# V's weight fold ahead of the first products, modulation in two parts, gate rows ahead of the scores, q's update one unit later

**Trace summary.** The page is one execution under the profiler, slowest core; times in us unless marked ns, Lnnn a source line. Parts: engine busy times, 40 slices in busy tenths (PEclk is TensorE's granted clock), DMA queues, the critical chain, the costliest instruction groups (busy, mean ns, idle before and its releaser), DMA issues.

```text
span 319.5 us, 5223 instructions
## 1 busy us (share of the span) xinstructions
PE 314.3 (98%) x2020; PEld 283.4 (89%) x2020; DVE 214.5 (67%) x415; ACT 157.5 (49%) x266; POOL 107.6 (34%) x131
## 2 busy tenths in 40 slices
PE   8999999999999999999999999999999999999996
PEld 6778989888999998898899888888999899899895
DVE  4786789887454769877743789897664675752531
ACT  2475565554243437717922486545622244950930
POOL 4521854253356546145011141240022233603311
PEclk9999999999999999999999999999999999999999
DMA  7920020700000000000000000000000000001001
GB/s 221 376 63 1 0 68 1 265 0 0 3 0 2 0 3 0 2 33 33 3 33 33 2 1 2 0 0 2 0 2 0 2 0 2 0 4 49 16 8 61
DMA packets 8025, 10.31 MB, mean 32 GB/s; under 512 B 704, under 2 KB 6592, under 8 KB 8000
## 3 DMA queue, kind: packets, MB, share of 16 engines
q1 hardware_dynamic: 8000, 9.98, 9.5%
HBM read 7.35 MB, written 2.10 MB: 30 GB/s over the span
## 4 chain that ended last, share of the span: by engine, by line
PE 87%; DVE 8%; ACT 3%; issue 1%; DVEq 0%
PE a_ps L190 13%; PE a_ps L189 13%; PE a_ps L188 13%; PE s_ps L188 11%; PE s_ps L190 11%; PE s_ps L189 11%; PE t_ps L1096 7%; DVE nmax L750 2%; PE t_ps L1023 2%; PE s_ps L938 2%; DVE k_lo L720 1%; PE s_ps L919 1%; ACT ht_hi L482 1%; DVE th L732 1%; DVE q_hi L718 1%
## 5 line engine op out<-in xcount | busy, mean ns | idle before, releaser
L514 ACT ACTIVATE pt_hi<-t_ps 128x512 fp32r<-128x512 f32 x64 | 34.9, 596 | 67.7 <-PE t_ps L1096 67.6
L750 DVE TENSOR_REDUCE nmax<-s_ps 128x1 f32<-128x1024 f32 x32 | 39.0, 1219 | 14.9 <-PE s_ps L190 14.8
L524 ACT ACTIVATE prob<-s_ps,nmax 128x1024 f32<-128x1024 f32 x32 | 35.8, 1118 | 13.2 <-DVE nmax L750 13.0
L744 DVE TENSOR_TENSOR pt_lo<-t_ps,pt_hi 128x512 fp32r<-128x512 f32 x64 | 40.9, 680 | 1.3 <-ACT pt_hi L514 1.3
L188 PE MATMUL s_ps<-k_hi,q_hi 128*128 128x512 f32 x96 | 38.4, 400 | 0.2 <-DVE k_lo L671 0.2
L190 PE MATMUL s_ps<-k_hi,q_lo 128*128 128x512 f32 x96 | 37.7, 393 | 0.0
L189 PE MATMUL s_ps<-k_lo,q_hi 128*128 128x512 f32 x96 | 37.5, 391 | 0.0
L344 POOL TENSOR_SCALAR prob<-prob,rinv 128x1024 f32<-128x1024 f32 x16 | 17.9, 1123 | 58.1 <-DVE rinv L754 58.1
L188 PE MATMUL a_ps<-v_hi,pt_hi 128*128 128x256 f32 x128 | 36.8, 288 | 0.0
L188 PE MATMUL a_ps<-w_hi,pt_hi 128*128 128x256 f32 x128 | 36.4, 284 | 0.0
L189 PE MATMUL a_ps<-w_lo,pt_hi 128*128 128x256 f32 x128 | 36.2, 283 | 0.0
(11 more groups left out here) (150 smaller groups left out, 760.0 us busy)
## 6 DMA issues: line engine op xcount, KB each, us to landing
w_raw<-w_t SPq DMA_DIRECT2D x2, 1024.0 KB, 6.3
out<-x_all SPq DMA_DIRECT2D x16, 128.0 KB, 1.7
x_all<-x SPq DMA_DIRECT2D x4, 256.0 KB, 4.8
wmod_raw<-wmod SPq DMA_DIRECT2D x1, 1024.0 KB, 8.2
x_all<-x SPq DMA_DIRECT2D x2, 512.0 KB, 9.7
wmod_raw<-wmod SPq DMA_DIRECT2D x1, 512.0 KB, 4.4
wattn_raw<-w_attn SPq DMA_DIRECT2D x1, 512.0 KB, 5.6
gates<-h SPq DMA_DIRECT2D x4, 128.0 KB, 2.5
```

The lines of the kernel that those rows point to most:

```text
L514: A(pt_hi[:, (u // 2) % 2, 4 * g:4 * g + 4, (u % 2) * P:(u % 2 + 1) * P], t_bank(b, "p", 2 * u + g)[:, :].rearrange("p (t n) -> p t n", n= ...
L524: A(prob[:, u % 3, :], s_ps[u % 2][:, :], ACT.Exp, bias=nmax[:, u:u + 1], accum_out=rsum[:, u:u + 1]).then_inc(exp_ready, 1)
L744: V.tensor_tensor(pt_lo[dst], t_bank(b, "p", 2 * u + g)[:, :].rearrange("p (t n) -> p t n", n=P), f(pt_hi[dst]), ALU.subtract).then_inc(pt ...
L750: V.tensor_reduce(nmax[:, u:u + 1], s_ps[u % 2][:, :], AX.X, ALU.max, negate=True).then_inc(nmax_ready, 1)
```

**Timings so far.**

| what | value |
|---|---|
| median of 3 runs | 323.59 us (321.91 to 323.62) |
| profiled execution, own time | 321.28 us |
| its span in the profile | 319.5 us |
| PE (matmul) busy | 314.3 us, 98% |
| PEld (weight load) busy | 283.4 us, 89% |
| DVE (VectorE) busy | 214.5 us, 67% |
| ACT (ScalarE) busy | 157.5 us, 49% |
| POOL (GpSimd) busy | 107.6 us, 34% |
| chain that ended last | PE 87%, DVE 8%, ACT 3%, issue 1% |
| granted TensorE clock | full in all 40 slices |

**Task.**

```python
mod = (silu(c) @ wmod).reshape(2, 6, 1, -1)
sa, ca, ga, sb, cb, gb = (mod[:, i] for i in range(6))
ga = (2 * (ga >= 0) - 1) * maximum(abs(ga), 0.25)      # gb in the same way
h = layernorm(x) * (1 + ca) + sa
Q, K, V = split(h @ c_attn_w + c_attn_b, 3)
A0 = softmax(Q[:, :, :128] @ K[:, :, :128].T * 0.25)
cam = tanh((A0 @ V[:, :, :128]) * cam_gate) @ K[:, :, :128].T
A = softmax(Q @ K.T * 0.25 + cam * (0.25 * layer_weight))
x = x + ga * ((A @ V) @ c_proj_w + c_proj_b)
h = layernorm(x) * (1 + cb) + sb
x = x + gb * (gelu(h @ proj1.T + b1) @ proj2.T + b2)
```

**Patch.**

- TensorE starts with `modulate_and_transpose`: the modulation's columns for the second 128 features (shift and scale) go to one PSUM bank and those for the first 128 to another, mixed with the transposes. Each modulation product now has 64 moving columns, 32 repeats of the 2 columns of the two batches, of which 2 are read. Two warm-up products after the transposes are gone; `fold_projection` stands there instead of within `first_half`.
- VectorE reads each part of the modulation from PSUM with two independent instructions (copy of the shift, scale plus 1) in place of a copy and an addition on the copied tile.
- For batch 0, ScalarE makes the high half of feature block 1, VectorE that of feature block 0 straight from PSUM, and ScalarE makes the full-precision h, which VectorE did before. Transposes of the second half run with block 1 first.
- `gate_rows` stands right after the second half's products, ahead of the first scores; the fourth value tile stands ahead of the second half; the gates' rectification is spread over three places on GpSimd.
- The first scores wait for k's low half for each 512 keys apart.
- `q_update` moves one unit later on VectorE.

```diff
 TensorE:
-            def modulation(n):
...
-                for v in range(4):
+            def modulation(n, parts):
+                for v in parts:
+                    o = mod_bank(n, v % 2)
                     w, col = (wmod1_raw, v * P) if n == 0 else (wmod2_raw, E + v * P)
                     for k in range(EC):
-                        last = M(o[:, :, v], w[:, k, col:col + P], sct[:, k, :], start=k == 0, stop=k == EC - 1)
-                last.then_inc((mod1_psum, mod2_psum)[n], 1)
+                        last = M(o[:, v * MOD_N:(v + 1) * MOD_N], w[:, k, col:col + P],
+                                 sct[:, k, :].rearrange("p (a b) -> p a b", a=1).to_broadcast([P, MOD_N // B, B]),
+                                 start=k == 0, stop=k == EC - 1)
+                return last
...
+            def modulate_and_transpose():
+                pe.wait_ge(wmod1_in, 16)
+                pe.wait_ge(sct_ready, 1)
+                modulation(0, (1, 3)).then_inc(mod1_psum, 1)
+                pe.wait_ge(ident_ready, 1)
+                pair_transpose(0, 1)
+                modulation(0, (0,))
+                pair_transpose(1, 1)
+                modulation(0, (2,)).then_inc(mod1_psum, 1)
+                pair_transpose(0, 0)
+                pair_transpose(1, 0)
...
             def first_half():
...
-                fold_projection()
...
             def second_half():
-                pe.wait_ge(mod_copied, 1)
+                pe.wait_ge(mod_ready, 2)
...
                 for k in (1, 0):
+                    low_high(3, k)
+                for k in (1, 0):
                     high_low(2, k)
-                for k in (1, 0):
-                    low_high(3, k)
...
             def scores(b, u):
-                if u == 0:
-                    wait(pe, qklo_ready, b, 3)
...
                 for g in range(2):
+                    if u == 0:
+                        wait(pe, qklo_ready, b, 2 + g)
...
             warm_up(6)
-            modulation(0)
-            pe.wait_ge(ident_ready, 1)
-            pair_transpose(0)
-            pair_transpose(1)
-            warm_up(2)
+            modulate_and_transpose()
+            fold_projection()
             first_half()
             first_value()
             v_project(0, 1)
+            v_project(0, 2)
+            h_transpose(0, 3)
             h_transpose(0, 2)
-            h_transpose(0, 3)
-            v_project(0, 2)
+            v_project(0, 3)
             for b in range(B):
                 if b == 0:
                     second_half()
-                    v_project(0, 3)
+                    gate_rows()
 VectorE:
-            def h_full(r):
...
-                V.tensor_scalar(h32[:, c, :], t_bank(0, "h", r)[:, :], modc[:, 0, c + 2:c + 3], modc[:, 0, c:c + 1],
-                                ALU.mult, ALU.add).then_inc(h32_ready, 1)
+            def h_high_dve(r):
...
+                V.tensor_scalar(ht_hi[:, c, n], t_bank(0, "h", r)[:, :], modc[:, 0, c + 2:c + 3], modc[:, 0, c:c + 1],
+                                ALU.mult, ALU.add).then_inc(hhi_dve, 1)
...
+            def mod_part(src, dst, scale, shift):
+                V.tensor_copy(dst[:, :, shift], src[:, :, shift])
+                V.tensor_scalar(dst[:, :, scale], src[:, :, scale], 1.0, None, ALU.add).then_inc(mod_ready, 1)
...
             pair_norm(0, 1)
-            mod_columns(0)
-            h_full(0)
-            h_full(1)
+            mod_columns_first(1)
+            mod_columns_first(0)
+            h_high_dve(0)
             h_low(1)
             h_low(0)
...
             pair_norm(1, 0)
+            v_low(0, 0)
             pair_norm(1, 1)
-            qk_low(0)
-            v_low(0, 0)
-            h_full(2)
-            h_full(3)
+            v_low(0, 1)
+            h_high_dve(2)
+            v_low(0, 2)
             h_low(3)
             h_low(2)
-            v_low(0, 1)
-            v_low(0, 2)
+            qk_low(0)
             qk_low(1)
+            v_low(0, 3)
...
                     if s < UNITS:
                         row_recip(b, s)
+                    for kind, k in fillers(b, s - 1):
+                        if kind == "ctx":
+                            q_update(b, k)
...
-                            if kind == "ctx":
-                                q_update(b, k)
 ScalarE:
             h_high(1)
-            h_high(0)
+            h_full(1)
+            h_full(0)
             wqk_high(1)
...
             h_high(3)
-            h_high(2)
-            v_high(0, 1)
-            v_high(0, 2)
+            h_full(3)
+            h_full(2)
+            v_high(0, 3)
```

More of the change, by code:

```diff
@@ L122, in adaln_block_kernel @@
         const_ready, ident_ready, bias_ready, lw_ready, exps_ready, plus1_ready, recip_ready, sct_ready, silu_ready, \
-            mod1_psum, mod2_psum, mod_copied, mod_ready, gate_psum, gate_copied, gates_spread, gate_abs, gate_sign, gate_floor, \
+            mod1_psum, mod2_psum, mod_ready, gate_psum, gate_copied, gates_spread, gate_abs, gate_sign, gate_floor, \
             wvp_psum, row_psum, row_added, const_other, consts_ready, wqk_hi_ready, wqk_lo_ready, \
@@ L126, in adaln_block_kernel @@
                 sem(n) for n in ("const_ready", "ident_ready", "bias_ready", "lw_ready", "exps_ready", "plus1_ready",
-                                 "recip_ready", "sct_ready", "silu_ready", "mod1_psum", "mod2_psum", "mod_copied",
+                                 "recip_ready", "sct_ready", "silu_ready", "mod1_psum", "mod2_psum",
                                  "mod_ready", "gate_psum", "gate_copied", "gates_spread", "gate_abs", "gate_sign", "gate_floor",
@@ L133, in adaln_block_kernel @@
         per = {}
+        hhi_act, hhi_dve, hfull = (sem(n) for n in ("hhi_act", "hhi_dve", "hfull"))
         def lsem(name, n):
@@ L143, in adaln_block_kernel @@
         ht_psum = lsem("ht_psum", 8)
-        h32_ready = lsem("h32_ready", 8)
-        hhi_ready = lsem("hhi_ready", 8)
+        h32_ready, hhi_ready = sem("h32_ready"), sem("hhi_ready")
         hlo_ready = lsem("hlo_ready", 8)
@@ L190, in mm3, with h_count, first_t @@
             return nc.tensor.matmul(o, st_lo, mv_hi, start=False, stop=last)
+        def h_count(b, r):
+            assert b or r >= 4
+            return 8 * b + r - 3
+        def first_t(r):
+            return {1: 1, 0: 2, 3: 3, 2: 4}[r]
         def fillers(b, s):
-            prep = {0: [("gate", 0)], 1: [("mod", 1)], 2: [("row", 0)]} if b == 0 else {}
+            prep = {1: [("mod", 1)], 2: [("row", 0)]} if b == 0 else {}
             work = {0: [("v", 3)] if b else [], 1: [("v", 4)], 2: [("v", 5)], 3: [("v", 6), ("qk", 4)], 4: [("v", 7), ("qk", 5)],
@@ L205, in adaln_block_kernel @@
             A_JOBS += [(b, "v", t) for t in range(3 if b else TH)]
+            A_JOBS += [(b, "gate", 0)] if b == 0 else []
             for s in range(UNITS):
@@ L217, in adaln_block_kernel @@
             T_JOBS += [(b, "p", n) for n in range(2 * UNITS)] + [(b, "h", r) for r in range(4, 8)]
-        T_READ_OUT = {"h": h32_ready, "p": ptlo_ready, "mod": mod_copied}
+        T_READ_OUT = {"p": ptlo_ready}
         def a_bank(b, kind, k):
@@ L233, in read_out, with mod_bank, mod_psum @@
                 return hlo_ready, k // 2 * 2 + 2
+            if kind == "h":
+                return h32_ready, h_count(b, k)
+            if kind == "mod":
+                return mod_ready, 3
             s = signals[kind]
             return s, b * per.get(s, 0) + k + 1
+        MOD_N = 64
+        def mod_bank(n, c):
+            return t_bank(0, "mod", 1) if n else (a_ps[1][:, :], s_bank(3))[c]
+        def mod_psum(n, c):
+            return mod_bank(n, c)[:, 0:4 * MOD_N].rearrange("p (v a b) -> p a b v", b=B, v=4)[:, 0, :, :]
         def gelu_of(n):
@@ L374, in ffn_const, with gate_magnitude @@
                 G.tensor_tensor(xt, xt, consts[:, b, 1, :], ALU.add).then_inc(x2c_ready, 1)
-            def floor_gates():
+            def gate_magnitude():
                 pool.wait_ge(gate_copied, 1)
@@ L381, in floor_gates, with floor_magnitude, gate_with_sign @@
                 G.tensor_tensor(gate_own, gate_own, gate_sgn, ALU.mult).then_inc(gate_abs, 1)
+            def floor_magnitude():
                 pool.wait_ge(gate_abs, 1)
                 G.tensor_scalar(gate_own, gate_own, 4.0, 0.5, ALU.mult, ALU.max).then_inc(gate_floor, 1)
+            def gate_with_sign():
                 pool.wait_ge(gate_floor, 1)
@@ L410, in _ @@
             wqk_low(1)
+            gate_magnitude()
             for b in range(B):
@@ L414, in _ @@
                         divide_by_sum(b, s)
+                    if b == 0 and s == 0:
+                        floor_magnitude()
                     if b == 0 and s == 1:
-                        floor_gates()
+                        gate_with_sign()
                     if b == 0 and s == 4:
@@ L468, in affine @@
                     act.wait_ge(hlo_ready, b * 8 + r - 1)
-                act.wait_ge(mod_ready, 1 + r // 4)
```

(95 more changed lines are left out.)

1 line of the change is left out of this document (added).

**Estimate beforehand.** TensorE was taken to bound the kernel, busy for 98% of the span. Terms 0.9 + 0.24 + 0.29 - 0.2 gave about 1.2 us, perhaps 1.8; from 323.59 us, with runs down to 321.91, it predicted 321.9 us, range 320.2 to 323.6.

**Effect.** Run time went down by 1.5%.

| what | before | after |
|---|---|---|
| median | 323.61 us (4 runs, 321.91 to 324.38) | 318.01 us (4 runs, 317.88 to 318.12) |
| ratio to before | | 0.9849, 95% interval 0.9812 to 0.9886 |
| profiled execution, own time | 321.28 us | 317.94 us |
| its span | 319.5 us | 316.1 us |
| PE busy | 314.3 us | 311.3 us |

The two profiled executions differ by only 3.4 us. So there are two things to explain: 3.4 us inside the profiles, and about 2.2 us outside them.

The account below looks back on a forecast made before the run.

Parts of the forecast that it names:

- the clock was full in all slices: Whole kernel: TensorE busy for 98% of the span, at the full granted clock in all forty slices.
- 64 moving columns cost about nothing: Modulation products: the 64 moving columns cost about nothing, as the weight loads set the pace.
- The head, predicted 1.2 us: First 28 us: 0.9 + 0.24 + 0.29 - 0.2, about 1.2 us saved, perhaps up to 1.8.
- the fold in place of the warm-up: At about 10.0 us the fold of V's weights replaces 1.03 us of warm-up products: about 0.9 us off the path.
- idle time 0.24: TensorE's idle time between 10.03 and 16.00 us goes, as two engines make h's halves in parallel: 0.24 us.
- a new wait on VectorE: VectorE must clear the first value tiles between two normalisations: some 0.2 us given back.
- The second half and the gate rows: Between 20.00 and 24.94 us, reordered second half and gate rows as filler should remove most of 0.29 us idle time.
- q's update, predicted nothing: The later q update frees VectorE from waits that TensorE hardly feels: nothing for the total.
- The counter-case: Gate rows delay first softmax, late q update a score unit per batch; head's gain lost, about 325 us; slower 0.07.

**Why the prediction had the direction right and the size wrong.**

The kernel went from 323.61 to 318.01 us, 5.6 us less. The forecast was 321.9 us, in 320.2 to 323.6: its terms added up to 1.2 us, and it took 1.7, since one run of the kernel before had reached 321.91. The gain is made up of three effects: about 2.2 us of granted clock, 2.4 us in the first 34 us of the kernel, and 1.0 us from q's later update. The first and the third were put at nothing, and one term of the second was four times too small.

- **The granted clock, about 2.2 us of the median; missed.** The prediction said that the clock was full in all slices and that 64 moving columns cost about nothing. The cost is right (at full clock nothing moves: with 64 columns alone put into the kernel before, the first transposes of probabilities, behind both modulations, start at 33.93 us against 33.92). But the profile of before shows one of the rare executions at full clock. Of 57 further executions of the kernel before, 48 ran with a lower mean clock and took 1.3 us (27 of them) or 3.0 us (21 of them) more by their medians. In a trace that caught this (of the kernel before with nothing but q's update one unit later), the granted clock is 0.50 from about 9.5 to 12.9 us, right behind the modulation's 2-column products, while the row of busy time says 100%. With nothing but 64 columns put into the kernel before, ten of ten executions stayed at full clock and the median fell by 0.41% (interval 0.15% to 0.68%). With 2 columns put back into the changed kernel, 7 of 10 executions lost clock, and with 2 columns in the first modulation alone 9 of 10, where the changed kernel lost it in none of 8. So going from 2 to 64 moving columns in the first modulation is shown to be what keeps the clock up in most executions. The size of 2.2 us is what is left of 5.6 us after the 3.4 us at full clock; the clock of the four first executions of the kernel before is not on record, but their times (321.91, 323.59, 323.62 and 324.38 us) fit one at the middle clock and three at the lowest. The step that failed is "the 64 moving columns cost about nothing", which priced the instruction and left out what it does to the clock. The sign was there to read: the runs of before span 321.91 to 323.62 us, the profiled one took 321.28.
- **The head, predicted 1.2 us, measured 2.38 us at full clock.** Along TensorE's order the lead is 1.46 us at the first value product. At the start of the second half's products it is 1.19 us: they start at 19.92 instead of 20.05, with one value tile, about 1.06 us, more already done. At their end it is 1.93 us, and 2.38 us behind the first scores and the gate rows.
    - Up to the second half the prediction's terms (the fold in place of the warm-up 0.9 us, idle time 0.24, less 0.2 for a new wait on VectorE) give 0.94 us against 1.19 measured. The new wait is 0.22 us: right. The 0.9 us are near the truth in part by luck. With the warm-up and the fold back in their old places and all else changed, the kernel loses 0.84 us, but only 0.33 us of it at the first value product. The other 1.13 of the 1.46 us are there with the warm-up in place: ScalarE starts on h's high half at 9.22 us instead of 9.99, and the stretch that the fold was to fill is 0.68 us long (9.66 to 10.34) instead of 1.20 (9.72 to 10.92); in the changed kernel the fold also waits for its own weights, until 9.82 us. What the fold's new place saves beyond this is a wait for VectorE two value tiles later. How the 1.13 us divide between the divided modulation and the changed engines for h was not tried.
    - The second half and the gate rows were put at 0.29 us, the idle time in the busy row between 20.00 and 24.94 us. They brought 1.19 us (2.38 less 1.19); this is the mis-sized term. Of this, 0.74 us lie in the second half's 12 products, which took 20.05 to 23.55 us before and 19.92 to 22.68 after. The weight loads among them waited 0.42 us for h's high half and 0.41 us for its low half:

```profile
20.05 1.06 PE L953 MATMUL s_ps<-ht_hi,wqk_hi 128*128 128x512 f32 x2
...
20.61 0.19 PEld L953 LDWEIGHTS s_ps<-ht_hi,wqk_hi 128*128 128x128 f32 x1 [0.42 <-ACT ht_hi L482]
...
22.29 0.19 PEld L962 LDWEIGHTS s_ps<-ht_lo,wqk_hi 128*128 128x128 f32 x1 [0.41 <-DVE ht_lo L663]
...
23.55 0.34 PE L188 MATMUL a_ps<-wv_hi,ht_hi 128*128 128x384 f32 x1
```

The matmuls ahead of these loads are recorded as stretched, so the row of busy time called this time busy. Which part of the new order of transposes, products and engines shortened these waits was not tried. The other 0.45 us answer to the wait for k's low half ahead of the first scores (their first weight load was held up for 0.48 us), which the gate rows now fill. In the new order they fill more than that: with the gate rows alone put back behind the first scores, TensorE waits 0.73 us for k's low half within the scores, and the loss is 1.28 us. The 0.84 and 1.28 us of these two trials need not add up, since each was made with the other part of the change in place.
- **q's update, predicted nothing, measured 0.69 to 1.03 us.** The reason given was that the waits which the late update takes from VectorE are hardly felt by TensorE. What was felt was the order. Four instructions (54.16 to 55.81, 1.65 us) stood on VectorE ahead of the row maximum and of the `pt_lo` that frees TensorE's transpose bank, in a stretch where VectorE is busy for 17.54 of 20 us (40 to 60 us). The late update alone shortens the stretch from the first probability transposes to the last transposes by 1.03 us in the kernel before; taken back from the changed kernel it costs 0.69 us. The chain of waits of before showed this: at 52 to 58 us and at 202 to 217 us it leaves TensorE and runs through `q_lo`, `th`, the maximum and `pt_lo`.
- **The counter-case did not come.** It was feared that the gate rows ahead of the first scores would delay the first softmax and that the late update would delay a score unit in each batch. The gate rows stand in a wait: the first row maximum starts at 25.99 instead of 26.62 us, and the second scores start 2.17 us sooner. The late update delays no score unit: TensorE's waits show none for q.

The 2.38 us of the head and the 1.02 us behind it are the 3.40 us between the profiled executions (319.5 and 316.1 us).

The Trainium skill, "TensorE: Matmul & The Clock Gate", section "Part 1: The HAM clock gate (the "warmup" mystery)", says that the clock is set "based on how busy the PE has been recently" and names two levels, 1.2 and 2.4 GHz. The traces agree on the levels (0.50 and 1.00). The profile's busy share is not the measure to read it by: the rows have TensorE at 100% busy when the clock fell. With 64 columns per product the modulation lasts as long (the 16 records of the second one are followed by the next product after 1.71 us with 2 columns and after 1.70 us with 64), and the clock stayed up.

**What to carry to other kernels.**

Compare the profiled execution's time with the median and the scatter before anything is summed. Here they differed by 0.7% (321.28 against 323.59 us), because the profile showed another kind of execution than most of the timed ones; the mean granted clock of each execution tells which. Matmuls whose pace is set by their weight load can be given more moving columns at no cost, here 64 for 2 (33.93 against 33.92 us at a place behind them), and early in a kernel, between load waits, that can keep TensorE's clock. In the order of an engine that serves TensorE, put what frees a bank or feeds the softmax ahead of what is needed a unit later, even if that engine is only two thirds busy over the whole span: here this was worth 1.03 us of 320.

**What the runs showed of the hardware.**

- The loss of clock differs from execution to execution of one kernel and comes in steps. In the kernel before the means of 1.00, 0.994 and 0.989 went with medians of 320.91, 322.19 and 323.92 us. In the two traces that caught it, a mean of 0.995 goes with about 3.4 us at half clock and one of 0.988 with about 6.8 us.
- The wait ahead of the first modulation seems to have a part in it, but was not varied alone. The two traces that caught the loss had 2 columns and had waited 0.96 and 1.56 us for wmod; in the second the clock fell only 0.6 us into the products. By its weight load, TensorE had waited 1.45 and 1.96 us in these two, and 0.73 and 0.84 us in the two traces with 2 columns that kept full clock. With 64 columns the clock stayed full behind a wait of 0.89 us (1.37 us by the weight load).
- 64 columns make the loss rare, not impossible: with them, 5 of 32 executions of the changed kernel and its variants ran at about 0.995, all of them in the variants with the early q update (2 of 10) or with the gate rows moved back (3 of 10). The profiled executions of these two waited for wmod longer (0.89 and 0.73 us) than the others with 64 columns (0.47 us at most). Where the clock fell in the five is not traced.
- Times also move with the landing of the first loads, at full clock: the fold started at 9.82 us in one profiled execution of the changed kernel and at 10.59 in the other, and from the first transposes of probabilities to the last transposes both needed the same, 249.54 and 249.52 us. Differences taken behind the head are therefore good to some hundredths of a us, those in the head only after the loads are taken off.
- VectorE and GpSimd slow each other. In the kernel after, the addition to `th` that starts at 54.81 takes 1.24 us where it takes 0.42 us elsewhere (at 65.22 us, for one), beside a GpSimd instruction from 54.49 on, which takes 1.30 us where it mostly takes 1.12. The same pair does so again at 203.61 us (1.24 and 1.29 us).

```profile
54.49 1.30 POOL L369 TENSOR_SCALAR prob<-prob,rinv 128x1024 f32<-128x1024 f32 x1 [3.97 <-DVE rinv L794]
```

The Trainium skill, "GPSIMD Engine Reference", section "1. Specifications", says that GpSimd shares its SBUF interfaces with VectorE, with contention for VectorE instructions that have two SBUF inputs; this addition has two, and the trace agrees.
